# Moving GpSimd's additions between its weight splits, and regrouping TensorE's first products

**Trace summary.** How to read it: one execution, slowest core, us unless ns; L and a number is a source line. 1 busy time by engine, 2 the same in 40 slices (tenths; PEclk the granted TensorE clock), 3 DMA queues, 4 the chain that set the end, 5 groups by cost and what they waited for, 6 DMA issues and landing times.

```text
span 132.5 us, 1688 instructions
## 1 busy us (share of the span) xinstructions
PE 116.3 (88%) x560; PEld 95.6 (72%) x560; DVE 82.8 (62%) x163; ACT 82.9 (63%) x117; POOL 65.7 (50%) x68
## 2 busy tenths in 40 slices
PE   6399997999789999999999990199999999999960
PEld 2079545544579898999999980189999999999950
DVE  1650285666668788658798400789765765765992
ACT  3023867442659996978878850156877877877910
POOL 3169047900330007999999999897330330330710
PEclk9977998569999999999999999658999999999998
DMA  3995001440000000495736000021040040000003
GB/s 83 288 366 228 0 0 16 147 161 0 0 0 0 2 5 0 101 315 185 265 116 196 3 0 0 2 95 43 0 138 0 7 137 1 0 0 0 0 2 139
DMA packets 3865, 10.08 MB, mean 76 GB/s; under 512 B 728, under 2 KB 1096, under 8 KB 3856
## 3 DMA queue, kind: packets, MB, share of 16 engines
q1 hardware_dynamic: 3152, 9.43, 21.2%
q10 hardware_dynamic: 672, 0.55, 1.4%
q0 software_dynamic: 32, 0.00, 0.0%
HBM read 9.49 MB, written 0.49 MB: 75 GB/s over the span
## 4 chain that ended last, share of the span: by engine, by line
PE 48%; POOL 26%; ACT 9%; DVE 7%; DMA 4%; issue 3%; DVEq 0%; POOLq 0%
PE bank L864 17%; PE bank L839 15%; POOL wel L320 14%; POOL weh L318 9%; DMA rows_sb<-in_bias_rows 4%; PE bank L710 3%; ACT prod L402 3%; PE bank L731 2%; ACT hidh L410 2%; PE bank L773 2%; PE bank L787 2%; POOL cf L326 1%; PE bank L706 1%; PE bank L780 1%; PE bank L702 1%
## 5 line engine op out<-in xcount | busy, mean ns | idle before, releaser
L583 DVE TENSOR_TENSOR hidl<-prod,hidh 128x896 fp32r<-128x896 f32 (+1 forms) x37 | 46.3, 1257 | 18.2 <-ACT hidh L410 18.2
L402 ACT ACTIVATE prod<-bank,col_sb 128x896 f32<-128x896 f32 (+1 forms) x37 | 33.5, 906 | 21.0 <-PE bank L839 13.7
L410 ACT CAST hidh<-prod 128x896 fp32r<-128x896 f32 (+1 forms) x37 | 31.1, 841 | 1.1
L326 POOL TENSOR_TENSOR cf<-cf,kf 128x448 f32<-128x448 f32 x12 | 16.9, 1415 | 24.6 <-DVE kf L627 24.5
L864 PE MATMUL bank<-hidl,weh 128*128 128x448 f32 x64 | 19.8, 378 | 6.0 <-DVE hidl L583 6.0
L839 PE MATMUL bank<-xth,weh 128*128 128x448 f32 x64 | 19.8, 378 | 0.0
L864 PE MATMUL bank<-hidh,weh 128*128 128x448 f32 x64 | 19.5, 374 | 0.0
L839 PE MATMUL bank<-xtl,weh 128*128 128x448 f32 x64 | 19.5, 373 | 0.0
L839 PE MATMUL bank<-xth,wel 128*128 128x448 f32 x64 | 19.5, 373 | 0.0
L864 PE MATMUL bank<-hidh,wel 128*128 128x448 f32 x64 | 19.4, 373 | 0.0
L320 POOL TENSOR_TENSOR wel<-we_sb,weh 128x512 fp32r<-128x512 f32 x12 | 18.4, 1532 | 1.0
(11 more groups left out here) (111 smaller groups left out, 118.6 us busy)
## 6 DMA issues: line engine op xcount, KB each, us to landing
we_sb<-in_w_experts SPq DMA_DIRECT2D x8, 512.0 KB, 4.4
route_b<-route_scratch SPq DMA_DIRECT2D x8, 448.0 KB, 3.9
out<-vf SPq DMA_DIRECT2D x2, 224.0 KB, 1.9
tb<-in_tab_b SPq DMA_DIRECT2D x1, 297.0 KB, 6.9
ta_c<-in_tab_ctx SPq DMA_DIRECT2D x1, 274.8 KB, 4.9
wa_sb<-in_w_attn SPq DMA_DIRECT2D x1, 256.0 KB, 5.5
x_sb<-in_x ACTq DMA_DIRECT2D x1, 224.0 KB, 4.0
x_sb<-in_x SPq DMA_DIRECT2D x1, 224.0 KB, 3.7
```

The source lines that it names most:

```text
L326: gp.tensor_tensor(acc[:, half, :], acc[:, half, :], scaled[:, half, :], ALU.add).then_inc(acc_ok, 1)
L402: act.activation(hid[:, n % 2, halves, :], bank[:, 2 * (n % 2):2 * (n % 2) + 2, 0:TOK][:, halves, :], ACT.Gelu, bias=col_sb[:, P_B1 + n:P_ ...
L410: act.copy(hidh[:, n % SLOTS, halves, :], hid[:, n % 2, halves, :]).then_inc(hid_hi, 1)
L583: ve.tensor_tensor(hidl[:, n % SLOTS, halves, :], hid[:, n % 2, halves, :], hidh[:, n % SLOTS, halves, :].bitcast(F32), ALU.subtract).then ...
```

**Starting point.**

| | before |
|---|---|
| median of 3 executions | 135.31 us (135.04 to 135.76) |
| the profiled execution | 134.32 us |
| its span | 132.5 us |
| mean granted TensorE clock over the span | 0.931 |
| busy: PE, ACT, DVE, POOL | 116.3, 82.9, 82.8, 65.7 us |

**Computes.**

```python
x = x + tanh(g_xattn[0]) * xattn(layernorm(x), ctx, ctx, Wq, bq, Wk, bk, Wv, bv, Wo, bo)
x = x + tanh(g_ffn[0])   * ffn(layernorm(x), W1, b1, W2, b2, Wr, br)

# xattn, per batch row and head (x: 16 x 56 x 128; 16 heads of 8; context cut to 56 positions)
corr      = irfft(rfft(Q) * conj(rfft(K))).mean(-1)   # over the 8 columns of a head
w, idx    = top_k(corr, 4);  w = softmax(w)
out       = sum_k w[k] * roll(V, -idx[k]);  return out @ Wo + bo

# ffn, 896 tokens, 8 experts, 128 -> 512 -> 128
logits    = x @ Wr + br
weights   = softmax(where(logits >= second largest, logits, -inf))
h         = gelu(x @ W1[e] + b1[e])                   # erf form
out       = sum_e weights[:, e] * (h @ W2[e] + b2[e])
```

**Patch.** Five edits, in the order of the diff:

- TensorE's twelve fillers become thirteen, all ahead of the first wait, and the context spectra stand ahead of the opened projections.
- SP loads six experts in a row instead of five.
- GpSimd splits expert 2 (cast, and rests in pieces of 128) between the rests of expert 1 and the two steps of the second norm.
- GpSimd's additions of expert 1 follow the split of expert 5, those of expert 2 the split of expert 6, those of expert 3 the split of expert 7; experts 4 to 6 come at the end, as before.
- ScalarE normalises the second half of the input before it copies `xf`, and takes the second half of the values earlier. TensorE's `values(1)` stands ahead of `head_sums(1)`, `add_residual(0)` ahead of `weight_spectra(0)`, `add_residual(1)` ahead of `weight_spectra(1)`.

```diff
-FILL_FIRST, FILL_SECOND = 7, 5
+FILL = 13
...
-        LEAD_BY_SCALAR = 2
+        LEAD_BY_SCALAR, EARLY = 2, 3
...
-        SPLITS = [2 * (H // PIECE if e < LEAD_BY_SCALAR else 1) for e in range(E)]
+        SPLITS = [2 * (H // PIECE if e < EARLY else 1) for e in range(E)]
...
-            for e in range(RING + LEAD_BY_SCALAR):
+            for e in range(RING + EARLY):
                 load_expert(e)
...
-                if e >= 1 and e + RING + LEAD_BY_SCALAR - 1 < E:
-                    load_expert(e + RING + LEAD_BY_SCALAR - 1)
+                if e >= 1 and e + RING + EARLY - 1 < E:
+                    load_expert(e + RING + EARLY - 1)
...
+            def lead(e, k):
+                gp.tensor_copy(weh[:, e, k, :], we_sb[:, e % RING, k, :]).then_inc(lead_p, 1)
+                gp.wait_ge(lead_p, 2 * (e - LEAD_BY_SCALAR) + k + 1)
+            for e in range(LEAD_BY_SCALAR, EARLY):
+                gp.wait_ge(in_we[e], 16)
+                for k in range(2):
+                    lead(e, k)
+                    rest(e, k)
             invert(1, 0)
             invert(1, 1)
             gp.wait_ge(route_ok, 1)
...
+            for e in range(EARLY, E):
+                gp.wait_ge(in_we[e], 16)
+                for k in range(2):
+                    lead(e, k)
+                    gp.tensor_tensor(wel[:, e, k, :], we_sb[:, e % RING, k, :], weh[:, e, k, :].bitcast(F32),
+                                     ALU.subtract).then_inc(we_split, 1)
+                if e >= 5:
+                    add_expert(e - 4)
+            for e in range(E - 4, E - 1):
+                add_expert(e)
...
             context_spectra(0)
             context_spectra(1)
+            normalise(x_sb, 0, 1)
             x_spectra(0)
-            normalise(x_sb, 0, 1)
...
             exponentials(0)
+            take(v_proj, 0, vf, 0, v_ok, 1)
             weights_turned(0)
             lead(1, 0)
+            exponentials(1)
             lead(1, 1)
-            exponentials(1)
-            take(v_proj, 0, vf, 0, v_ok, 1)
             weights_turned(1)
...
-            keep_busy(FILL_FIRST, 3)
+            keep_busy(FILL, 3)
+            context_spectra(0)
+            context_spectra(1)
             pe.wait_ge(dc_ok, 1)
             pe.wait_ge(in_rows, 16)
             for half in range(2):
                 open_projection(0, 6, half)
                 open_projection(1, 4, half)
-            keep_busy(FILL_SECOND, 3)
-            context_spectra(0)
-            context_spectra(1)
...
             correlations(0)
+            values(1)
             head_sums(1)
             weights_turned(0)
             correlations(1)
+            add_residual(0)
             weight_spectra(0)
-            values(1)
             repeated(0)
             weights_turned(1)
-            add_residual(0)
+            add_residual(1)
             weight_spectra(1)
             output_products(0)
             repeated(1)
             attention(0)
-            add_residual(1)
```

More of the change, by code:

```diff
@@ L314, in _, with add_expert @@
             gp.wait_ge(route_ok, 1)
-            for e in range(LEAD_BY_SCALAR, E):
-                gp.wait_ge(in_we[e], 16)
-                for k in range(2):
-                    gp.tensor_copy(weh[:, e, k, :], we_sb[:, e % RING, k, :]).then_inc(lead_p, 1)
-                    gp.wait_ge(lead_p, 2 * (e - LEAD_BY_SCALAR) + k + 1)
-                    gp.tensor_tensor(wel[:, e, k, :], we_sb[:, e % RING, k, :], weh[:, e, k, :].bitcast(F32),
-                                     ALU.subtract).then_inc(we_split, 1)
-            for e in range(1, E - 1):
+            def add_expert(e):
                 for half in range(2):
```

**Outcome.** Change in run time: -7.7%.

The changed kernel takes **124.69 us** (median of 4 executions, 123.56 to 128.87), the kernel before beside it 135.18: a ratio of 0.923, 95% interval 0.909 to 0.938. The forecast was 124.4 (122.6 to 126.6). The profiled execution took 124.15 us, with a span of 122.3 instead of 132.5: 10.2 us less, where the sum had 10.95.

The account below looks back on a forecast made before the run. TensorE, busy 88% of the span, was taken as the bound, with time to win in gaps and low-clock stretches. 8.35 + 3.1 - 0.5 = 10.95 us off 134.32 gives 123.4; keeping the 0.99 to the median, 124.4 us (122.6 to 126.6).

Parts of the forecast that it names:

- the sum: Whole kernel: 8.35 us from the additions plus 3.1 from start and ScalarE, less 0.5 for expert 2's split: 10.95 us.
- Additions between the splits: Expert part: without VectorE's wait for GpSimd, TensorE's gap (6.15 us) and the low clock behind it (2.20) go: 8.35 us.
- The start: TensorE's front: context spectra from 6.7 at the full rate, first x_spectra at 9.8 instead of 12.18: 2.4 us earlier.
- ScalarE: Attention front: two normalising instructions leave the place between xf and kf, so the keys are ready 0.7 us earlier.
- Dense products between sparse ones: Middle of TensorE's attention: costs of 2.5 us against gains of 2.3, taken as 0; bounds 0.6 gained, 1.7 lost.
- the clock falls in the front all the same: Rival, front: low clock persists among sparse head_sums and correlations; repeated(0) costs 0.7, early residual 1.0 more: 126.1 us; chance 0.15.
- Expert 2 ahead of the second norm: GpSimd before the second norm: split ends at 31.6, variances come at 31.1, so the norm is 0.5 us late.
- the split runs free: Rival, GpSimd's expert 2 split: casts at 0.61, ends at 30.4, the norm waits for nothing: 123.9 us; chance 0.20.
- signs named for a wrong forecast: Changed profile: TensorE gap behind hidl or weh, first x_spectra after 11, or second norm's rstd after 33.
- The slower rival: Expert part: clock lowered inside one dense run of some 84 us, 7.4 us more per expert, 147 at three; chance 0.02.

Follow-up runs that it names:

- old middle: Changed kernel with TensorE's and ScalarE's instructions between the first correlations and second attention ordered as in the kernel before; start and GpSimd as changed: 122.50 us, ratio 0.908.
- expert 2 split where it was: Changed kernel with one number put back, so expert 2 is split behind the routes as before: 125.89 us, ratio 0.919.
- additions last: Changed kernel with all of GpSimd's additions behind all splits again, expert 2 still split early: 126.89 us, ratio 0.939.
- residual behind: Changed kernel with only add_residual(0) moved behind weight_spectra(0): 122.29 us median, executions from 121.22 to 126.99.
- best kernel: Changed kernel with the middle's order of before, plus six fillers, two each behind correlations(0), head_sums(1) and correlations(1): 120.82 us, ratio 0.887.
- best kernel with the old start: Kernel with the middle's old order and six fillers, given the start of before (seven fillers, opened projections, five fillers, context spectra): 125.68 us, ratio 0.925.
- fillers in the new middle: Changed kernel with add_residual(0) behind weight_spectra(0), plus two fillers behind head_sums(1) and two behind correlations(1): 122.66 us, ratio 0.899.

**Why the prediction was right, and which terms were not.**

- **Additions between the splits: 8.35 forecast, 8.37 measured.** The chain, take, `rest_of_hidden(14)`, third pair, clock, was as read, and no other wait took its place. GpSimd's first cast stood at 49.29 and the splits of expert 5 ended at 66.13, where the forecast had 47.9 and 63.7. Of this 1.4 us is what the front did not gain. Another 1.0 is a wrong reading: the forecast gave the six pairs half of the time of twelve, 15.8 us, but the first six, beside a busy VectorE, took 16.80 in the kernel before too, from 50.45 to the seventh cast (16.84 in the changed kernel):

```profile
67.25 1.48 POOL L318 CAST weh<-we_sb 128x512 fp32r<-128x512 f32 x1
```

  The cover left was 3.8 us, "over 4" by the forecast. The experiments add that the early split of expert 2, which the sum did not credit with anything here, would have removed more than half of the loss alone.
- **The start: 2.4 forecast, 2.49 measured.** The sixteen spectra ran at the full rate, 2.08 us against 2.1. But 2.4 was the distance to a quick execution; the old start has a form that is 1.35 to 1.6 us slower (13.53 and 13.77 against 12.18). That is also a likely reason why the profiled execution of before lay 0.99 below the median, a distance which the forecast carried over and the changed kernel has only half of (124.15 to 124.69). It isn't shown, for the other executions have no profile.
- **ScalarE: 0.7 forecast, 0 at `wraw`.** The keys of the first half came 0.3 us earlier than the start alone gives (VectorE's first product 12.88 against 15.68: 2.80), but `wraw` led by 2.39. VectorE works the scores of both halves ahead of the first half's correlation, and the second product, at 15.41, waits 0.73 us for the second half's keys: it leads by 2.39. The two products in the kernel before:

```profile
15.68 1.12 DVE L513 TENSOR_TENSOR prod<-bank,kf 128x928 f32<-128x928 f32 x1 [6.46 <-ACT kf L365]
...
17.80 1.12 DVE L513 TENSOR_TENSOR prod<-bank,kf 128x928 f32<-128x928 f32 x1 [0.32 <-ACT kf L365]
```

  The step failed by following one half and not the queue behind it. This edit was not run by itself.
- **Dense products between sparse ones: 0 forecast, 1.2 us lost** (2.39 at `wraw`, 1.16 at `var`), inside the bound of 1.7. This is the step that failed. The working charged the residual 1.0 us and let `repeated(0)` win it back, "2.3 less 2.5". At the low clock the residual took 1.89 from its start to that of `weight_spectra(0)`, which stood behind it with everything that hangs on the shifts: all of the lead was gone at 22.40, and `repeated(0)` at 1.91 gave back only what it no longer waited for. The rival "the clock falls in the front all the same" had this mechanism, and so the forecast's time came true with a rival's mechanism. The profiled executions let the order and the clock be told apart, by the time from the first half's `wraw` to the second norm's first `var`:

| order of the middle | clock fell | clock held |
|---|---|---|
| of before | 12.73 (kernel before), 12.65 (old middle) | 10.98 (old middle, six fillers) |
| changed | 13.96 (changed kernel), 15.23 (expert 2 split where it was, fell earlier) | 12.44 (additions last) |
| changed, residual behind | none | 11.37 |

  At either level of the clock the changed order takes more time than the old one: 1.2 to 1.3 us where the clock fell for about as long (13.96 against 12.73 and 12.65), 1.5 us where it held. With the clock held it is 0.3 quicker than the kernel before, and that is the clock's gain and not the order's. Of what it costs with the clock held, 1.07 are the residual's place, close to the 1.0 that the working charged; the gain set against it, 1.34 for a `repeated(0)` that no longer waits behind the values, did not outweigh it.
- **Expert 2 ahead of the second norm: 0.5 forecast, 0 measured.** `rstd` started at 33.16 on the variances, after 1.24 us in which GpSimd was idle. Both casts took 0.61, the lower bound, and so the rival "the split runs free" held in its mechanism. But the start of the split was misread: the rests of expert 1 ended at 25.30 + 1.69 = 26.99 and not at 25.6, so the split ended at 31.92 all the same. The norm did not wait for it because the variances came 2 us later than forecast. The Trainium skill (GPSIMD Engine Reference, section 8, Key points) says that GpSimd meets contention from VectorE instructions with two SBUF inputs; the rows agree: 0.61 in the front, where `tw` and `wown` read PSUM, and 1.36 to 1.50 in the experts for casts that start within a `rest_of_hidden` of both halves. With an earlier front the queue comes close to what the forecast read. In the run with the additions last the first cast took 1.02, as it started within VectorE's `of`, which adds two SBUF tiles; the split ended at 28.96 + 2.09 = 31.05, and the variances came at 31.24, so that `rstd` waited only 0.26 us for them:

```profile
31.32 1.04 POOL L282 TENSOR_TENSOR rstd<-var,minus_half 112x4 f32<-112x4 f32 x1 [0.26 <-DVE var L510]
```

  In the best kernel, with ScalarE's old order, it has 1.24 us of room.
- **The sum.** 10.95 forecast, 10.2 measured. The front was 1.4 too high, and the quicker chunks behind the old gap, 0.7, were only named as a bound. The median came within 0.3 us because these errors, and the distance to the median, nearly cancelled; that is luck. The range was earned by the largest term alone. Its lower end is also added up wrongly: 124.4 less 0.5, 0.6 and half of 0.9 is 122.85, not 122.6.
- **What the changed profile should show.** No take waits, no gap and two low stretches fewer: right. Context spectra from 6.7, done by 8.8: right. `tw` of the second half at 28.2 and `rstd` at the end of the split: wrong, 30.04, and at the variances. One of the signs named for a wrong forecast did appear: `rstd` at 33.16, behind 33. It tells of the front, and the front is what failed. The slower rival, a clock that falls in one dense run, did not occur: 1.00 in both expert windows above.

**What to carry to other kernels.**

When a buffer is freed by an engine that has other work queued, put the freeing instruction between that work and count the queue in front of it; here one of two reorderings took nearly all of the loss and the other more than half, so their gains may not be added. A dense product moved into a sparse stretch is only free where nothing on the critical chain stands behind it: charge it at the low clock's price and ask who is queued. Fillers in the gaps of a stretch, in the order that was already right, held the clock for 1.7 us net and made the time steady, where the dense products put there on purpose did neither.

**What the runs showed of the hardware that was not expected.**

- The same order of instructions in the attention held the full clock in one kernel's profiled execution and fell to 0.57 on average from 20 to 28 us in another's, with no difference in TensorE's code ahead of it. The start had run at another pace, with 1.74 us for the last six fillers where the clock held later and 2.77 where it fell, but other runs show that this does not decide it: it fell behind 1.56 us of fillers (expert 2 split where it was) and held behind 2.73 (fillers in the new middle). From 14 to 20 us, ahead of the fall, TensorE is shown busy for 5.53 of 6.00 us where it fell and for 5.26 where it held. What decides it stays open.
- At the start the granted clock of the records is not to be trusted. In the best kernel with the old start, the clock's row shows full speed throughout, but its context spectra took 3.05 us against 1.94 in the best kernel itself. The thirteen fillers of the changed kernel follow each other every (5.73 - 0.6) / 12 = 0.43 us under a granted clock of 1.00, where two fillers in the middle of the best kernel are 0.21 apart (0.59 us for two, 0.38 for one): that is the low level. The Trainium skill (TensorE: Matmul & The Clock Gate, Part 1) gives 426.7 ns from start to start at 512 columns for the cold array, and the trace agrees.
- VectorE and GpSimd lengthen each other, and it is the one that starts second which pays. Two rows of VectorE's timeline in the changed kernel, beside the additions shown above:

```profile
70.10 1.09 DVE L599 TENSOR_TENSOR hidl<-prod,hidh 128x896 fp32r<-128x896 f32 x1 [1.00 <-ACT hidh L426]
72.53 1.94 DVE L599 TENSOR_TENSOR hidl<-prod,hidh 128x896 fp32r<-128x896 f32 x1 [1.34 <-ACT hidh L426]
```

  The subtraction from 70.10 on takes 1.09 us, and the addition that starts at 70.19 takes 2.03: it ends 1.03 after the subtraction does. The addition from 72.36 on takes 1.16, and the subtraction from 72.53 on 1.94: it ends 0.95 after the addition. So the second of the two does next to nothing until the first is done. The Trainium skill (SBUF — State Buffer, section "SBUF: two separate sides") says that of such two instructions the one that starts first holds the shared ports for its whole length and the other blocks; these rows agree, with 2.03 us where an addition left alone takes 1.12. The forecast took durations at a slow and a quick end for these instructions, where the order of their starts tells which it is. That is most of the 5.7 us by which GpSimd is busy for longer, and it cost nothing here, since neither was waited for.
